# Sixteen expert blocks between the stages of the last batch's routing

## What was changed

The table is made twice. `early_table` runs on VectorE in step 68 of `STEPS`, from the counts of the first three batches, and lists 16 blocks that those batches fill whole; `late_table` runs after the last batch's ranks and lists the other 23. The total goes from 40 to 39. A new list, `LAST_STEPS`, walked by all engines, puts ten of the sixteen early blocks between the stages of the last batch's routing (one ahead of the transposition of the attention output and one ahead of the output projection, two ahead of the second norm, one ahead of each of its transposition and the logits, two ahead of the choice, one ahead of the ranks; one more stands ahead of the writing of the pads), and the rest behind. On GpSimd the result scatters of the blocks and the scatter of the last batch's rows come in the order of this list.

```diff
-NBLK = -(-(2 * NB * T + NE * (P - 1)) // P)
-NBLK += -NBLK % 4
-NQ = NBLK // 4
+
+
+EARLY = (2 * (NB - 1) * T - NE * (P - 1)) // P // 4 * 4
+NBLK = (2 * NB * T + NE * (P - 1)) // P
+LATE = NBLK - EARLY
+LATE_ROOM = LATE + -LATE % 4
...
+            def pad_even():
+                sp.wait_ge(table_ready, 1)
+                for e in range(0, NE, 2):
+                    row = sp.value_load(free_row[0:1, e:e + 1], min_val=e * REGION, max_val=(e + 1) * REGION - P)
+                    sp.dma_start(rows_dram[ds(row, P), :], c_pad).then_inc(pad_saved, 16)
 
             def load_block(n):
-                row = sp.value_load(first_rows[0:1, n:n + 1], min_val=0, max_val=NE * REGION)
-                sp.dma_start(blk[:, n % 4, :], rows_dram[ds(row, P), :]).then_inc(blk_loaded[n % 4], 16)
-
-            sp.wait_ge(table_ready, 2)
-            sp.wait_ge(rows_sent, 16 * 2 * NT)
-            sp.wait_ge(pad_saved, 16 * (NE + 1))
-            for n in range(NBLK):
+                if n == 0:
+                    sp.wait_ge(early_ready, 1)
+                    sp.wait_ge(rows_sent, 16 * 2 * QT * (NB - 1))
+                if n == EARLY:
+                    sp.wait_ge(table_ready, 2)
+                    sp.wait_ge(rows_sent, 16 * 2 * NT)
+                    sp.wait_ge(pad_saved, 16 * (NE + 1))
                 if n >= 4:
                     sp.wait_ge(blkT_ps, n - 3)
                     sp.wait_ge(where_done, n - 3)
+                row = sp.value_load(first_rows[0:1, n:n + 1], min_val=0, max_val=NE * REGION)
+                sp.dma_start(blk[:, n % 4, :], rows_dram[ds(row, P), :]).then_inc(blk_loaded[n % 4], 16)
+
+            for n in range(4):
                 load_block(n)
+            for what, n in LAST_STEPS:
+                if what == "turn blk" and n + 4 < NBLK:
+                    load_block(n + 4)
+                elif what == "pads":
+                    pad_even()
...
@@ block.gpsimd
+            for what, n in LAST_STEPS:
+                if what == "out":
+                    second_deviation(n)
+                elif what == "ranks":
+                    send_rows(n)
+                elif what == "down":
+                    send_result(n)
...
@@ block.scalar
+            for what, n in STEPS + LAST_STEPS:
...
+                elif what == "pads":
+                    pad_odd()
+                elif what == "turn blk":
+                    copy_blkT(n)
+                elif what == "up":
+                    silu(n)
+                elif what == "turn hid":
+                    copy_hidT(n)
...
@@ block.vector
+            def early_table():
...
+                nb = EARLY
...
+                early_tabled(nc.vector.tensor_scalar(e1(4), e1(3), float(EARLY), None, ALU.min))
...
+                nc.vector.tensor_tensor(first_rows[:, 0:nb], S[6][:, 0:nb], block_row[:, 0:nb], ALU.add).then_inc(early_ready, 1)
...
+                nc.vector.tensor_copy(experts[:, 0:nb // 4], S[1][:, 0:nb // 4]).then_inc(early_ready, 1)
...
+            def late_table():
...
+                nc.vector.tensor_copy(free_row[:], expert[0:1, 1]).then_inc(table_ready, 1)
...
+                tabled(nc.vector.tensor_tensor(e1(4), e1(3), early[:, 0:NE], ALU.subtract))
...
+                nc.vector.tensor_scalar(first_rows[:, EARLY:], S[1], begin[:, 0:1], float(NE * REGION),
+                                        ALU.add, ALU.min).then_inc(table_ready, 1)
...
+                nc.vector.tensor_copy(experts[:, EARLY // 4:], S[5][:, 0:LATE_ROOM // 4]).then_inc(table_ready, 1)
...
+                elif what == "early table":
+                    early_table()
+                elif what == "late table":
+                    late_table()
+                elif what == "up":
+                    keep_where(n)
+                    product(n)
+                elif what == "down":
+                    result(n)
...
@@ block.tensor
+            def turn_blk(n):
+                if n == 0:
+                    pe.wait_ge(heads_copied, NU)
+                pe.wait_ge(blk_loaded[n % 4], 16 * (n // 4 + 1))
+                if n:
+                    pe.wait_ge(blkT_copied, n)
+                nc.tensor.transpose(ps_o[:, 0:P], blk[:, n % 4, 0:E], eye[:]).then_inc(blkT_ps, 1)
+
+            of = []
+
+            def experts_of(p):
+                if p == 0:
+                    pe.wait_ge(early_ready, 2)
+                if p == EARLY // 4:
+                    pe.wait_ge(table_ready, 3)
+                packed = pe.value_load(experts[0:1, p:p + 1], min_val=0, max_val=NE ** 4 - 1)
+                return [(packed >> 3 * i) & (NE - 1) for i in range(4)]
+
+            def up(n):
+                if n == 0:
+                    pe.wait_ge(experts_loaded, 16 * 5)
+                    pe.wait_ge(exp_done, 2 * QT * NU)
+                if n % 4 == 0:
+                    of.extend(experts_of(n // 4))
+                pe.wait_ge(blkT_copied, n + 1)
+                if n >= 2:
+                    pe.wait_ge(hid_done, n - 1)
+                for w in range(2):
+                    last = nc.tensor.matmul(ps_b[:, 2 * (n % 2) + w, 0:HID], blkT[:, n % 2, :], w13[w][:, ds(of[n], 1), :],
+                                            start=True, stop=True)
+                last.then_inc(up_done, 1)
+
+            def turn_hid(n):
+                if n == 0:
+                    pe.wait_ge(max_read, NM * NU)
...
+    at += [(41, "experts", 1), (57, "experts", 2), (68, "early table", 0)]
...
+def last_steps():
+
+    order, done = [("heads", NU - 1), ("turn blk", 0)], 0
+
+    def blocks(k):
+
+        nonlocal done
+        for n in range(done, done + k):
+            if n + 1 < NBLK:
+                order.append(("turn blk", n + 1))
+            order.append(("up", n))
+            if n >= 1:
+                order.append(("turn hid", n - 1))
+            if n >= 2:
+                order.append(("down", n - 2))
+        done += k
+
+    for what, k in (("attn", 1), ("out", 1), ("norm2", 2), ("turn", 1), ("logits", 1), ("gate exp", 0), ("choose", 2),
+                    ("scale", 0), ("ranks", 1), ("late table", 0), ("pads", 1)):
+        blocks(k)
+        order.append((what, NB - 1))
+    blocks(NBLK - done)
+    return order + [("turn hid", NBLK - 1), ("down", NBLK - 2), ("down", NBLK - 1)]
+
+
+STEPS, LAST_STEPS = steps(), last_steps()
```

More of the change, by code:

```diff
@@ L166, in build_block @@
         dest = sb("dest", [P, NT, 2], I32)
-        table_in = sb("table_in", [1, NBLK * NE + NE * NE + NE + 2 * NBLK])
+        table_in = sb("table_in", [1, LATE_ROOM * NE + NE * NE + NE + 1 + 2 * LATE_ROOM])
         free_row = sb("free_row", [1, NE], I32)
-        first_rows = sb("first_rows", [1, NBLK], I32)
-        experts = sb("experts", [1, NQ], I32)
+        first_rows = sb("first_rows", [1, EARLY + LATE_ROOM], I32)
+        experts = sb("experts", [1, (EARLY + LATE_ROOM) // 4], I32)
+        early = sb("early", [1, NE + 1])
+        begin = sb("begin", [1, NE + 1])
+        step = sb("step", [1, NE])
+        wide = sb("wide", [1, 2, LATE_ROOM, NE])
+        narrow = sb("narrow", [1, 8, LATE_ROOM])
         route = sb("route", [P, 12, QT * NE])
@@ L244, in build_block @@
         rows_sent = sem("rows_sent")
+        early_step, early_ready = sem("early_step"), sem("early_ready")
         table_step, table_ready = sem("table_step"), sem("table_ready")
@@ L458, in _, with send_result @@
             split(5)
-            for b in range(NB):
+            for b in range(NB - 1):
                 second_deviation(b)
-                if b < NB - 1:
-                    second_norm(b)
+                second_norm(b)
                 send_rows(b)
-            for n in range(NBLK):
+            def send_result(n):
                 k = n % 4
@@ L558, in _, with pad_odd, copy_blkT, silu @@
             round_part1(1)
-            for what, n in STEPS:
+            def pad_odd():
+                act.wait_ge(table_ready, 1)
+                for e in range(1, NE, 2):
+                    row = act.value_load(free_row[0:1, e:e + 1], min_val=e * REGION, max_val=(e + 1) * REGION - P)
+                    act.dma_start(rows_dram[ds(row, P), :], c_pad).then_inc(pad_saved, 16)
+            def copy_blkT(n):
+                act.wait_ge(blkT_ps, n + 1)
+                if n >= 2:
+                    act.wait_ge(up_done, n - 1)
+                nc.scalar.copy(blkT[:, n % 2, :], ps_o[:, 0:P]).then_inc(blkT_copied, 1)
+            def silu(n):
+                act.wait_ge(up_done, n + 1)
+                if n >= 2:
+                    act.wait_ge(hid_done, n - 1)
+                nc.scalar.activation(gate[:, n % 2, :], ps_b[:, 2 * (n % 2), 0:HID], ACT.Silu).then_inc(gate_done, 1)
+            def copy_hidT(n):
+                act.wait_ge(hidT_ps, n + 1)
+                if n >= 2:
+                    act.wait_ge(down_done, n - 1)
+                nc.scalar.copy(hidT[:, n % 2, :], ps_a[:, n % 2, 0:HP]).then_inc(hidT_copied, 1)
+            for what, n in STEPS + LAST_STEPS:
                 if what == "x":
```

(182 more changed lines are left out.)

27 lines of the change are left out of this document (3 added, 24 removed).

## What the kernel has to compute

```python
x = x + attention(layernorm(x), wq, w_down, wk_up, wv_up, wo)       # softmax over 16 heads
xf = layernorm(x).reshape(2048, 128)
scores = softmax(xf @ gate_w.T)                                     # 8 experts
_, sel = top_k(scores + expert_bias, 2)
top_scores = take_along_axis(scores, sel, axis=1).reshape(-1)
order = argsort(sel.reshape(-1), stable=True)                       # 4096 rows, sorted by expert
routed = xf[order // 2] * top_scores[order][:, None]
for e in range(8):                                                  # rows of expert e only
    y[rows of e] = (silu(routed @ w1[e]) * (routed @ w3[e])) @ w2[e]  # 128 -> 352 -> 128
x = x + zeros.at[order // 2].add(y)
```

## Baseline

| what | us |
|---|---|
| device time, median of 3 (lowest to highest) | 411.3 (409.89 to 414.0) |
| the profiled execution, its own time / its span | 410.7 / 408.9 |
| TensorE busy in the span | 299.5 |
| 262.0 to 294.5, last routing: VectorE / ScalarE / GpSimd busy | 13.35 / 4.06 / 9.25 |
| VectorE, choice of experts of the last batch, 275.09 to 278.70 | 3.6 |
| ScalarE, scaling the last batch's 8 row tiles | 2.44 |
| VectorE, block table, 280.21 to 285.51 | 5.3 |
| ScalarE's table load ahead of the first SiLU | 1.28 |
| last up-product (begins 386.20) to the end of the span | 22.7 |

### Its profile

One profiled execution on the slowest core, in us unless ns is written; L12 is line 12 of the kernel. 1 busy time (PEld: TensorE's weight loads), 2 busy tenths in 40 slices (PEclk: granted clock), 3 DMA queues, 4 the chain that ended last, 5 costly groups with the idle time before them and its releaser, 6 DMA issues.

```text
span 408.9 us, 6422 instructions
## 1 busy us (share of the span) xinstructions
PE 299.5 (73%) x1898; PEld 167.3 (41%) x1898; DVE 233.5 (57%) x687; ACT 162.7 (40%) x330; POOL 118.0 (29%) x125
## 2 busy tenths in 40 slices
PE   3674087898889896898778788730199999999920
PEld 1230032334334343444323343320067878787710
DVE  3748176868767878588768744148023433443405
ACT  1111002455537556365445456502044545454400
POOL 1522032214113500704007312514304444343420
PEclk9966556969989999699969986975579999999975
DMA  7125755021412013490003300103211121222028
GB/s 212 47 77 170 208 176 153 19 57 41 119 58 81 21 41 117 110 323 23 2 2 105 92 1 12 42 2 59 65 39 54 55 64 47 64 56 60 21 70 240
DMA packets 29065, 32.73 MB, mean 80 GB/s; under 512 B 5034, under 2 KB 26797, under 8 KB 28303
## 3 DMA queue, kind: packets, MB, share of 16 engines
q1 hardware_dynamic: 21080, 22.76, 19.4%
q10 hardware_dynamic: 5648, 5.34, 4.6%
q0 software_dynamic: 2304, 4.22, 3.2%
HBM read 23.70 MB, written 9.52 MB: 81 GB/s over the span
## 4 chain that ended last, share of the span: by engine, by line
PE 55%; DVE 22%; DMA 6%; SPq 6%; issue 6%; POOL 2%; ACT 2%; POOLq 0%; DVEq 0%; ACTq 0%
PE ps_b L1110 12%; DVE negmax L674 8%; PE ps_a L968 8%; PE ps_b L991 7%; PE ps_o L1007 7%; PE ps_a L1125 6%; PE ps_a L1119 3%; DMA x_sb<-L_attn_x 3%; SPq L296 3%; PE ps_m L936 3%; PE ps_m L1015 2%; POOL rows_dram L442 2%; PE ps_b L932 1%; DMA stack<-y_dram 1%; PE ps_m L1042 1%
## 5 line engine op out<-in xcount | busy, mean ns | idle before, releaser
L674 DVE TENSOR_REDUCE negmax<-ps_a 128x1 f32<-128x512 f32 (+3 forms) x176 | 108.3, 639 | 29.4 <-PE ps_a L968 26.8
L515 ACT ACTIVATE work<-ps_b 128x1024 f32<-128x1024 f32 (+3 forms) x128 | 83.8, 703 | 84.6 <-PE ps_b L991 83.0
L968 PE MATMUL ps_a<-stack 96*128 96x512 bf16 (+3 forms) x256 | 70.9, 335 | 27.5 <-DVE negmax L674 23.9
L991 PE MATMUL ps_b<-stack 99*128 99x512 bf16 (+3 forms) x256 | 62.1, 329 | 1.7 <-ACT work L515 1.5
L469 POOL DMA_INDIRECT y_dram<-stack x40 | 39.1, 978 | 64.1 <-DVE stack L884 44.2
L1110 PE MATMUL ps_b<-stack 128*128 x160 | 56.4, 477 | 0.0
L442 POOL DMA_INDIRECT rows_dram<-rows,place x32 | 31.2, 976 | 86.6 <-DVE place L785 66.9
L968 PEld LDWEIGHTS ps_a<-stack 96*128 96x128 bf16 x256 | 22.4, 101 | 81.5 <-DVE negmax L674 62.5
L1007 PE MATMUL ps_o<-work,v_aug 128*32 128x128 f32 (+3 forms) x512 | 51.3, 475 | 0.1
L598 ACT ACTIVATE stack<-ps_b 128x352 f32<-128x352 f32 x40 | 18.5, 463 | 37.9 <-PE ps_b L1110 37.9
L879 DVE TENSOR_TENSOR stack<-ps_b,stack 128x352 f32<-128x352 f32 x40 | 21.0, 524 | 21.9 <-ACT stack L598 21.8
(11 more groups left out here) (125 smaller groups left out, 309.1 us busy)
## 6 DMA issues: line engine op xcount, KB each, us to landing
stack<-k_dram SPq DMA_DIRECT2D x27, 128.0 KB
stack<-q_dram SPq DMA_DIRECT2D x9, 384.0 KB
stack<-L_ffn_w ACTq DMA_DIRECT2D x2, 1408.0 KB, 12.9
stack<-rows_dram SPq DMA_DIRECT2D x40, 64.5 KB
stack<-y_dram SPq DMA_DIRECT2D x8, 256.0 KB, 4.9
k_dram<-parts SPq DMA_DIRECT2D x12, 128.0 KB, 1.8
q_dram<-parts SPq DMA_DIRECT2D x12, 128.0 KB, 1.8
stack<-c_qrows SPq DMA_DIRECT2D x3, 384.0 KB
```

The source lines that it names most:

```text
L515: nc.scalar.activation(prob[:, v % 2, 2 * j:2 * j + 2, 0:n], ps_b2[:, j, :, 0:n], ACT.Exp, scale=SCALE).then_inc(exp_done, 1)
L674: nc.vector.tensor_reduce(to[:, a:a + nh, qt], ps_a[:, m % 2, 0:nh * P * (qt + 1)].rearrange("p (a k) -> p a k", a=nh), AXX, ALU.max, nega ...
L968: last = nc.tensor.matmul(ps_a[:, m % 2, a * keys:(a + 1) * keys], qs(b, h, qt * P, P, SHIFT_ROW), ks(b, h, 0, keys, SHIFT_ROW), start=Tru ...
L991: last = nc.tensor.matmul(ps_b2[:, j, a, 0:T - kt * P], ks(b, h, kt * P, P, ROWS), qs(b, h, kt * P, T - kt * P, ROWS), start=True, stop=True)
```

## Measured

| | before | after |
|---|---|---|
| device time, median (lowest to highest, 4 runs each) | 412.16 us (409.89 to 414.0) | 398.58 us (395.58 to 400.76) |
| profiled execution: own time / span | 410.7 / 408.9 | 397.14 / 395.0 |

What follows compares the result with a forecast made beforehand. TensorE, nearly idle before the first block, bounds the blocks at 2.29 us each. Block 14 at about 314.5 plus twenty-four blocks gives 369.5 against 386.20, saving 16.7: 411.3 - 16.7 = 394.6, predicted as 395 us, range 388 to 402.

Steps and rivals of the forecast that it cites:

- The main cause: Between last scores and first block: block work moves into TensorE's idle stretch, saving at most most of 26 idle us.
- That the idle stretch is filled, but not all of it counts: TensorE works 5.99 of 32.5 us before the first block; three reasons keep the change from winning all the idle time.
- this second half: Eight more blocks ahead of the ranks push the last batch's row scatter from 280.59 to about 298.5.
- That block 0 delays the attention's transposition, to about 270.5 from 263.60: Last routing: block 0 waits for the third batch's rows, is turned at about 266.6, then runs at half clock.
- That the row scatter begins at about 298.5: Last batch's row scatter on GpSimd: begins at about 298.5, not 280.59, behind eight more blocks and the stages.
- the named terms (18.3, 4 and 5 us): Ahead of the row scatter: eight blocks 18.3, stages' matmuls about 4, low clock, table loads and in-order waits about 5.
- The step that missed: Behind the row scatter: results 8 to 11 queue, blocks 12 and 13 finish near 312, block 14's up-products begin about 314.5.
- That this queue is a wait that costs: Row scatter holds GpSimd about 10 us; VectorE needs block 8's queued result landed for block 12, so TensorE idles.
- That the table and the pads hide in this wait: Late table and pads are covered by the wait for results queued behind the row scatter; no separate size given.
- One block less: Over the blocks: one block is dropped, at 2.29 us a block.
- one such restart, near 312: After blocks 12 and 13 finish near 312, TensorE is idle and its clock down again; 2 us allowed.

## Looking back

### Why the prediction was right, and where a step missed

The forecast was 395 us from a kernel of 411.3, a gain of 16.7 in its sum; the kernel went from 412.16 to 398.58, a gain of 13.6. Direction, mechanism and range (388 to 402) held; the wait behind the row scatter was put too short by about 3 us. The stretch below runs from the last copy of attention heads to the last block's up-products, in one trace of each kernel.

- **The main cause.** The gain comes from starting blocks before the last batch's rows, table and pads are done, and it shows in the stretch: 124.57 us before, 111.21 after, 124.73 with the same tables and 39 blocks but no early start (412.06 us against 413.64 for the kernel before on that chip, ratio 0.9967 with an interval of 0.9924 to 1.001).
- **That the idle stretch is filled, but not all of it counts.** TensorE's idle time from 262 us on fell from 27.2 to 12.2 us. With all sixteen early blocks behind the routing, so that only the table, the pads, the row scatter and its landing are covered, the stretch already took 114.54 us and the kernel 403.59. The ten blocks put between the stages therefore bring only 3.3 us more (5 us by the medians). The nine of them ahead of the last batch's places are worth 9 x 2.29 = 20.6 us of work, but they push the row scatter back by 18.1 us, from 19.39 to 37.44 us after the last copy of heads. The prediction had this second half too.
- **That block 0 delays the attention's transposition, to about 270.5 from 263.60.** It came at 269.87, and two misses offset each other in that. Block 0 was turned at 265.11 and not at 266.6, since the third batch's last scatter was issued at 259.74 and not at 261.52; from there to the attention's transposition it took 4.76 us and not 3.9.
- **That the row scatter begins at about 298.5.** It began at 298.81, and part of that closeness is luck. From 270.5 the named terms (18.3, 4 and 5 us) give 297.8 and not 298.5. Of the 28.9 us measured from 269.87 on, 6.4 are neither block work at 2.29 us nor the stages' own matmuls, where the forecast had 5 us in one lump. The largest single wait in it, 3.02 us of TensorE behind ScalarE's scaling of the rows, was not named. Two more table loads of ScalarE stood in that lump, and they are there, 1.28 us each, around the gate's exponential. The Trainium skill (ScalarE: Activation LUTs, What ACT_TABLE_LOAD costs) gives about 1.28 us for the load and about 1.38 us more for a drain at every switch. The load agrees. The drain doesn't show here: the load that begins at 285.21 stands 0.01 us behind the end of a copy, and the first SiLU begins at 286.51, 0.02 us behind the end of the load.
- **The step that missed.** The prediction let results 8 to 11 queue behind the row scatter, made block 12 wait, and put block 14's up-products at 314.5. In fact each result is sent two blocks late in the order, so result 7 is the first behind the scatter, and block 11 waits for it, until 311.84. So it is block 13's up-products that begin near the forecast time (314.98), and block 14's begin at 317.63: 3.1 us late, one block of 2.29 us, 0.5 us because block 13's begin that much behind the forecast time, and 0.4 us because block 13 ran partly at the lower clock. The 24 blocks from there took 54.95 us, 2.29 each, as forecast. These 3.1 us are the whole miss (16.7 - 13.6 = 3.1).
- **That this queue is a wait that costs.** Shown: with eight result buffers instead of four the stretch took 108.31 us instead of 111.21, and the kernel 396.89 us. A GpSimd scatter's own time doesn't end the wait: result 7's occupies the engine from 308.91 to 309.90 and releases VectorE 1.94 us later. The Trainium skill (Perfetto Trace Analysis, DMA Instruction — SWDGE (GPSIMD)) says that the profiled end is that of writing the descriptors and not of the data; the trace agrees.
- **That the table and the pads hide in this wait.** Not wholly. Moving block 8 from ahead of the last batch's ranks to behind them started the row scatter 3.4 us earlier, and the stretch stayed (111.50 us), since the late table then held block 8's product until 302.81 and ScalarE's pads held TensorE until 310.04. VectorE's wait for result 7 ended there at 310.81, so two waits of like length lie side by side.
- **One block less.** The prediction counted its 2.29 us in full. With the placement undone the stretch was no shorter than before: 0.4 us go into an output projection at a lower granted clock (0.68 against 1.00, eight matmuls in 1.57 us instead of 1.16), 0.85 between the first load and block 0's up-products, where the read of the experts' numbers now stands between a transposition and the first up-products (argued from the code, no run isolates it), 0.45 into a clock that rose one block later, and 0.8 into the blocks behind, nearly all of it one late landing that may not come back in other executions.

### What to carry to other kernels

Work put between the stages of a serial chain delays the chain by its own length on every in-order engine; count what it wins as the work placed less the delay of what follows. Here that estimate is 20.6 - 18.1 = 2.5 us, and 3.3 us were measured in the stretch, though the two kernels compared also differ in their later waits. The larger and cheaper gain was work behind the chain that doesn't need its result and so covers a table, pads and a scatter that were bare before. When two kinds of transfer share a queue, count which item is the first behind the long one, and from there which buffer is waited for: one index off was one whole block here.

### What the hardware showed that I hadn't expected

TensorE paid for idle gaps with its clock, and more often than expected: the prediction allowed for one such restart, near 312, and there were two. After gaps of 3.02 us (to 295.73) and 3.28 us (to 312.82) it resumed at the lower of its two clock levels: 2.71 us for block 9's four up-product matmuls instead of 1.35, and 0.87 for three transpositions instead of 0.49. The granted clock was 0.76 and 0.83 in these 10 us stretches and 1.00 from 320 on. After a gap of 0.99 us (to 303.76) the same transpositions took 0.52. With eight result buffers the slow matmuls didn't follow a gap at once: after 2.79 us (to 304.61) the three transpositions took 0.52 us and the granted clock was still 1.00 up to 306.1; only the up-products at 306.16 were slow, 2.62 us at a granted clock of 0.53 (306.1 to 309.3). Over the blocks of the changed kernel the lower clock made the three kinds of block matmul dearer by about 4.5 us in all.
